# A decoder layer on one core: the products with W_O follow the transposes by two token tiles instead of one

### Which function is being tuned?

```
# causal self-attention with a compressed K/V and a rotary part shared by 16 heads
scores = (q.k + q_rope.k_rope) / sqrt(48);  w = softmax(causal scores)
attn   = w @ v
x1 = layernorm(x + attn @ W_o)
# cross-attention on a context of 77 rows, one head
x2 = layernorm(x1 + softmax(mask(q2 @ k2.T / 16)) @ v2)
# mixture of 8 experts, the 2 best for each token
out = layernorm(x2 + sum_e gate_e * (silu(x2 @ w1_e) * (x2 @ w3_e)) @ w2_e)
```

### What was edited?

The products with W_O of a tile are issued two iterations after its transposes instead of one, on PE and DVE alike, so the loops there have ten iterations instead of nine. Where PE and DVE in iteration t had the products and the addition of tile t-1, they now have those of tile t-2. The step of ACT stays where it was. `atth` and `attl` get a third slot each, and ACT waits for the products of three tiles ago instead of two.

```
-        atth = at("atth", [P, 2, 2, P], F32R)
-        attl = at("attl", [P, 2, 2, P], F32R)
+        atth = at("atth", [P, 3, 2, P], F32R)
+        attl = at("attl", [P, 3, 2, P], F32R)
...
-                    for t in range(NT + 1):
+                    for t in range(NT + 2):
...
-                        if t >= 1:
+                        if 1 <= t <= NT:
                             u = t - 1
                             pe.wait_ge(s_t1r, b * NT + u + 1)
...
-                        nxt(t)
-                        if t >= 1:
+                        if t <= NT:
+                            nxt(t)
+                        if t >= 2:
+                            u = t - 2
                             pe.wait_ge(s_t2l, b * NT + u + 1)
...
-                                terms += [(atth[:, u % 2, c, :], vh), (attl[:, u % 2, c, :], vh), (atth[:, u % 2, c, :], vl)]
+                                terms += [(atth[:, u % 3, c, :], vh), (attl[:, u % 3, c, :], vh), (atth[:, u % 3, c, :], vl)]
...
-                        if t >= 2:
-                            act.wait_ge(s_t3, b * NT + t - 1)
-                        act.activation(atth[:, t % 2, :, :], ps[:, 2 + t % 2, 0:D].rearrange("p (c n) -> p c n", c=2),
+                        if t >= 3:
+                            act.wait_ge(s_t3, b * NT + t - 2)
+                        act.activation(atth[:, t % 3, :, :], ps[:, 2 + t % 2, 0:D].rearrange("p (c n) -> p c n", c=2),
                                        ACT.Copy).then_inc(s_t2h, 1)
...
-                    for t in range(NT + 1):
+                    for t in range(NT + 2):
                         if t < NT:
                             dve.wait_ge(s_t1, b * NT + t + 1)
...
-                        nxt(t)
-                        if t >= 1:
+                        if t <= NT:
+                            nxt(t)
+                        if t >= 2:
+                            u = t - 2
                             dve.wait_ge(s_t3, b * NT + u + 1)
                             dve.tensor_tensor(x1[:, u, :], ps[:, 4 + u % 2, 0:D], xr[:, u, :], ALU.add).then_inc(s_t3r, 1)
```

More of the change, by code:

```diff
@@ L1215, in batch @@
                                               ALU.mult).then_inc(s_t1r, 1)
-                        if t >= 1:
+                        if 1 <= t <= NT:
                             u = t - 1
                             dve.wait_ge(s_t2h, b * NT + u + 1)
-                            dve.tensor_tensor(attl[:, u % 2, :, :], ps[:, 2 + u % 2, 0:D].rearrange("p (c n) -> p c n", c=2),
-                                              atth[:, u % 2, :, :].bitcast(F32), ALU.subtract).then_inc(s_t2l, 1)
-                        nxt(t)
-                        if t >= 1:
+                            dve.tensor_tensor(attl[:, u % 3, :, :], ps[:, 2 + u % 2, 0:D].rearrange("p (c n) -> p c n", c=2),
+                                              atth[:, u % 3, :, :].bitcast(F32), ALU.subtract).then_inc(s_t2l, 1)
+                        if t <= NT:
+                            nxt(t)
+                        if t >= 2:
+                            u = t - 2
                             dve.wait_ge(s_t3, b * NT + u + 1)
```

### What did one profiled run look like?

One profiled execution on the slowest core, in us unless ns is written; L12 is line 12 of the kernel. 1 busy time (PEld: TensorE's weight loads), 2 busy tenths in 40 slices (PEclk: granted clock), 3 DMA queues, 4 the chain that ended last, 5 costly groups with the idle time before them and its releaser, 6 DMA issues.

```text
span 1693.9 us, 25772 instructions
## 1 busy us (share of the span) xinstructions
PE 1423.8 (84%) x7580; PEld 991.2 (59%) x7581; DVE 774.4 (46%) x1640; ACT 625.2 (37%) x1327; POOL 329.9 (19%) x424
## 2 busy tenths in 40 slices
PE   4799998768999876899987799997619999999980
PEld 3555555545555654555555555554408888888870
DVE  3554443755454375544437655433563333333325
ACT  2124455212455421244552135453233333333323
POOL 5001111303111130311113031110051222222224
PEclk9768899866899986688998669899659999999995
DMA  4932210283221039222102922215051111111119
GB/s 141 228 60 39 39 40 2 100 172 92 38 39 41 1 112 173 78 38 39 41 1 111 169 83 39 38 40 199 21 166 43 51 50 53 50 50 50 50 40 298
DMA packets 87650, 131.78 MB, mean 78 GB/s; under 512 B 14881, under 2 KB 46753, under 8 KB 87393
## 3 DMA queue, kind: packets, MB, share of 16 engines
q1 hardware_dynamic: 73872, 100.91, 25.9%
q0 software_dynamic: 7936, 24.20, 3.9%
q10 hardware_dynamic: 5744, 5.43, 1.0%
HBM read 70.34 MB, written 40.98 MB: 66 GB/s over the span
## 4 chain that ended last, share of the span: by engine, by line
PE 67%; DVE 11%; DMA 6%; issue 5%; SPq 5%; POOL 3%; ACT 2%; DVEq 0%; ACTq 0%; POOLq 0%
PE ps L966 12%; PE ps L675 11%; PE ps L676 9%; PE ps L690 8%; PE ps L652 8%; PE ps L953 7%; PE ps L630 4%; DMA kas<-scr_k 3%; SPq L514 2%; PE ps L656 2%; PE ps L974 2%; DVE nmax L1154 2%; SPq L498 1%; POOL xs L464 1%; PE ps L936 1%
## 5 line engine op out<-in xcount | busy, mean ns | idle before, releaser
L1024 ACT ACTIVATE pT<-ps 128x512 f32<-128x512 f32 (+3 forms) x768 | 345.1, 493 | 499.3 <-PE ps L676 499.3
L652 PE MATMUL ps<-kas,qs 96*128 96x512 f32 (+2 forms) x768 | 270.7, 450 | 64.3 <-DMA kas<-scr_k 47.2
L675 PE MATMUL ps<-qs,kas 97*128 97x512 f32 (+2 forms) x768 | 320.6, 426 | 1.6 <-ACT pT L1024 0.5
L1154 DVE TENSOR_REDUCE nmax<-ps 128x1 f32<-128x640 f32 (+3 forms) x256 | 255.7, 1022 | 103.2 <-PE ps L656 99.6
L676 PE MATMUL ps<-qs,kbs 96*128 96x512 f32 (+2 forms) x768 | 278.7, 371 | 0.0
L675 PEld LDWEIGHTS ps<-qs,kas 97*128 97x128 f32 x768 | 156.6, 204 | 144.4 <-ACT pT L1024 116.0
L652 PEld LDWEIGHTS ps<-kas,qs 96*128 96x128 f32 x768 | 172.3, 250 | 92.8 <-DMA kas<-scr_k 41.6
L428 POOL TENSOR_SCALAR_AFFINE_SELECT pT<-pT 128x512 f32<-128x512 f32 x128 | 82.4, 643 | 667.1 <-ACT pT L1024 667.1
L1151 DVE TENSOR_REDUCE nmax<-ps 128x2 f32<-128x256 f32 (+3 forms) x128 | 105.2, 826 | 227.0 <-PE ps L656 223.9
L690 PE MATMUL ps<-pT,vaug 128*17 128x512 f32 (+3 forms) x1536 | 169.2, 513 | 11.0 <-POOL pT L428 10.9
L676 PEld LDWEIGHTS ps<-qs,kbs 96*128 96x128 f32 x768 | 156.7, 204 | 6.0
(11 more groups left out here) (194 smaller groups left out, 1733.1 us busy)
## 6 DMA issues: line engine op xcount, KB each, us to landing
xb<-xs SPq DMA_DIRECT2D x72, 129.0 KB, 2.1
scr_q<-stg SPq DMA_DIRECT2D x16, 512.0 KB, 3.1
scr_k<-stg SPq DMA_DIRECT2D x16, 512.0 KB, 2.8
qs<-rs SPq DMA_DIRECT2D x32, 256.0 KB, 8.2
kas<-rs SPq DMA_DIRECT2D x32, 256.0 KB, 8.3
qs<-scr_q SPq DMA_DIRECT2D x64, 128.0 KB, 5.6
kas<-scr_k SPq DMA_DIRECT2D x64, 128.0 KB, 6.5
kbs<-scr_k SPq DMA_DIRECT2D x64, 128.0 KB, 4.2
```

What stands on the lines that cost most here:

```text
L652: ins = pe.matmul(ps[:, slot + bank, 0:n_k], qs[0:KROWS, g % 2, h, i * P:(i + 1) * P], kas[0:KROWS, g % 2, h, k0:k0 + n_k], start=True, st ...
L675: pe.matmul(o, kas[:, g % 2, h, j * P:(j + 1) * P], qs[:, g % 2, h, w0:q1], start=True, stop=False)
L1024: act.activation(pT[:, u % 3, h, 0:q1 - q0], ps[:, s2_bank(n), q0 - w0:q1 - w0], ACT.Exp, scale=ATT_SCALE).then_inc(s_exp, 1)
L1154: dve.tensor_reduce(nmax[:, k:k + 1], ps[:, slot:slot + 2, :].rearrange("p s n -> p (s n)")[:, 0:(i + 1) * P], AX.X, ALU.max, negate=True) ...
```

### How fast was the old version?

| | us |
|---|---|
| three runs | 1706.83, 1673.45, 1701.45 (median 1701.45) |
| the profiled execution, whole | 1695.71 |
| its span in the trace | 1693.9 |
| mean granted TensorE clock | 0.863 of full speed |
| PE busy | 1423.8 |
| DVE busy | 774.4 |
| output stage, batch 0 (from the first `rden` to the last `x1`) | about 281.4 to 310.6 |
| output stage, batch 3 | about 1162.3 to 1188.4 |

### What was predicted before the run?

In the output stage PE and DVE wait for each other, tile by tile. Batch 3's 8.2 us and 1 us from batches 0 to 2 make 9 us less: 1690 us against 1699 unchanged, range 1671 to 1702.

### What happened to the run time?

Faster: a run takes 0.62% less time than it did.

| | before | after |
|---|---|---|
| median of 20 runs, us | 1692.56 (1673.45 to 1706.83) | 1678.59 (1668.01 to 1691.66) |
| ratio | 1 | 0.9938, 95% interval 0.9915 to 0.9961 |
| span of the profiled execution, us | 1693.9 | 1672.4 |

The changed kernel is faster by 0.6%, some 10.5 us (6.6 to 14.4), beyond its interval and well within 2%. The ratio leaves out five runs of the kernel before that lie more than 1.5% above its fastest, so it is nearer to 1 than the quotient of the two medians (0.9917).

The account below looks back on a forecast made before the run.

Parts of the forecast that it names:

- The period in batch 3: Batch 3's output stage: addition to addition falls from 2.96 to 1.83 us, DVE's own work, if PE has full clock.
- The gain of batch 3: Batch 3's output stage: 1.0 us at the start and 7.2 from second to eighth addition, 8.2 us less.
- The bound of 9.2 us: Batch 3's output stage: upper end of the gain, 9.2 us, with all of DVE's waits for products gone.
- The POOL chain: Batches 0 to 2: variances behind rotary unit 6 delay POOL's power; `attl` of tiles 6, 7 waits 2.7, 1.4 us.
- DVE's sum: Batches 0 to 2, per batch: 2.1 + 1.4 us lost, 1.4, 0.9 and 1.1 won back, +0.1 in all.
- ACT's copy of the compressed K/V: Batch 0: DVE waits 1.2 us for this copy; about 0.9 was to go, as PE runs further ahead.
- PE's side: Batches 0 to 2: projection unit 9 starts 0.9 us earlier; between 0.9 gained and 1.0 lost, 0.3 gained per batch.
- (a): Batches 0 to 2: POOL's chain costs nothing, about 3 us gained each, 17 us in all, 1682; chance 0.10.
- (b): Batch 3: PE at 1.2 GHz holds the stage; 3 to 4 us gained in all, 1695; chance 0.09.
- (c): Batches 0 to 2: PE's bunched idle time keeps the half clock beyond unit 11; slower, up to 1718; chance 0.06.
- (d): Output stage: the order changes but the engines meet at the same place; 0 us, 1699; chance 0.05.
- The sum: Whole kernel: 8.2 us from batch 3 and 1 from batches 0 to 2, 9 us less, forecast 1690 us.

Follow-up runs that it names:

- The order experiments: Changed kernel with POOL's rotary units 6 and 7 ahead of the power (0.9874), ACT's copies for them one place later (0.9808), or both (0.9845).

### Why was the prediction right?

**The period in batch 3** was worked out as 1.83 us from DVE's own instructions and measured as 1.81. The extra work on PE shows that DVE is what bounds it now: 0.36 us more for each tile left the period at 1.80, with the lag of one it cost all of it.

**The gain of batch 3** was put at 8.2 us and measured as 9.8 (10.0 to the end of the scores). The 1.6 us between lie in three places. I held the first addition fixed, 3.8 us behind the first reciprocal, and it came 3.4 behind. I placed the second addition 2.2 us behind the first, on the reckoning that PE would be at 1.2 GHz as it was at that place before, and it came 1.75 behind, since the clock was back at 1.00 from 1153 on. The 0.4 us of the first place are luck: at full clock the first addition comes 3.1 us behind the reciprocal with either lag, and the whole gain is 9.1. From the second addition to the eighth it was 10.8 us and not 11.5, mostly because the 0.5 us that I had added for small gaps were not there.

The bound of 9.2 us, the sum of DVE's waits for products, was no upper end. Behind a wait the addition starts after `attl` has ended; without one it starts 0.08 us before that end (1159.06 + 0.41 against 1159.39). Eight times 0.08 us is the 0.6 that was missing: DVE's idle time in the stage fell from 10.2 to 1.05 us, and the time in which it was busy from 15.5 to 14.9 with the same instructions.

**The POOL chain** was right in place and size: 2.7 and 1.4 us of waiting predicted, 2.69 and 1.20 measured, the norm back at 1.4 us. The order experiments show the cause, since each moves just the wait that it should. DVE's sum was predicted as +0.1 us per batch; the stages became 0.6, 1.0 and 0.6 shorter, of which 0.4 in batch 1 are a half clock at its start before. The term that was off is ACT's copy of the compressed K/V: its wait went whole (1.2 us, 0.9 predicted), and the two new waits cost 3.3 us more than before and not 3.5. **PE's side** was put at a start of unit 9 that is 0.9 us earlier; counted from the first reciprocal it was 0.5 in batch 0 (29.86 us behind it before, 29.33 after), 1.1 in batch 1 and 0.7 in batch 2. PE's return to the transposes of x1 was 0.7, 0.7 and 0.4 earlier where I took 0.3. To the end of the scores batches 0 to 2 gained 1.8 us together, against 1 predicted, and the lag there alone is not to be told from none.

**The rivals.** (a), that the POOL chain is free, falls by the waits. (b), batch 3 held at 1.2 GHz, falls by the clock of 1.00 and by 15.7 to 16.4 us in all eight kernels with the lag of two there. Its size was not tested: no run here has the lag of two at 1.2 GHz through the stage, and the lag of one then had a period of 3.86 us and not the 2.96 that I compared with. (c), a lasting half clock in batches 0 to 2, happened in its first half only: the low clock did come earlier, but ended within units 9 to 11, and no cost beyond them shows. (d) falls by the period.

**The sum** was 9 us, and 10.5 (6.6 to 14.4) were measured. (Its terms give 9.2, and the 1686.5 was worked out with that; at 9 it is 1686.7.) The absolute time, 1690 against 1678.6, was off by more than the mechanism was: I had set the kernel before at 1699 from three runs and a profile, and twenty runs have it at 1692.6. That is 6 of the 11 us; the other 5 are the medians, which lie 14.0 us apart where I took 9.

### What carries over to other kernels?

When two engines hand each tile back and forth, add up each engine's own work for a tile; if both sums are below the period, issuing the last step a tile later can take the period down to the larger of them. Here the sums were 1.80 and 1.4 us, the period fell from 2.96 to 1.81, and it needed no extra buffer. Then look at what hung on the moved step, here the variances and through them POOL's power: follow each queue in which such a step stands ahead of something else, and move the step in that queue too. A stage without filling work between gains most, even if it runs only once in four.

### What did the runs show of the hardware?

With a lag of one, batch 3's stage took 24.7, 25.7 (three kernels) and 29.9 us with the same instructions in it. The granted clock was 1.00 through the first, 0.57 for the 3 us around the first addition in the kernel before, and 0.50 for some 20 us in the last. With the lag of two it was 1.00 through the stage in seven of eight kernels, and back at 1.00 within 3 us in the eighth. What decides how long the clock stays low is not shown: PE was busy for 1.66 of 3 us at 1.00 in the first of these stages and for 2.07 of 3 us at 0.50 in the last, and no experiment here held everything else equal.

The Trainium skill, "Advanced Engine Details and Errata", section "VectorE Performance Modes", has VectorE's second port shared with GpSimd. The traces agree. The norm of four tiles took 2.48 us where 1.59 us of it lay beside POOL's instructions, 1.86 with 0.74 us beside them, and 1.38 where POOL was idle. Of the 2.48 us the fourth tile's instruction took 1.42, where it takes 0.40 alone: it started 0.02 us before POOL's subtraction (307.14) and ended 0.15 us behind it. With only 0.27 us beside the end of the subtraction the norm took 1.39 us, so the last quarter of a microsecond of POOL's instruction cost next to nothing.
